# Attention kernel in float32: groups of two tiles of m instead of three, scores from x as loaded, half of y copied across the partitions

### Which function is being tuned?

```python
# x: (2, 64, 96, 96) float32, so B=2, C=64, N=96*96=9216; all weights 64x64, biases 64
def _gn(v, G=32, eps=1e-5):            # 32 groups of 2 channels
    g = v.reshape(B_, G, C_ // G, H_, W_)
    m = jnp.mean(g, axis=(2, 3, 4), keepdims=True)
    s = jnp.var(g, axis=(2, 3, 4), keepdims=True)
    return ((g - m) / jnp.sqrt(s + eps)).reshape(v.shape)

def _L0_conv_ref(frame, ...):
    x = conv1x1(frame, theta_w, theta_b).reshape(B, Cc, N).transpose(0, 2, 1)
    y = conv1x1(frame, phi_w, phi_b).reshape(B, Cc, N)
    scores = jnp.einsum('bnc,bcm->bnm', x, y)
    attn = jax.nn.softmax(scores, axis=1)          # over n, for every m
    z = jnp.einsum('bnm,bmc->bnc', attn, x)
    z = z.transpose(0, 2, 1).reshape(B, Cc, H, Wd)
    return conv1x1(z, W_w, W_b)

return x + _L0_conv_ref(_gn(x), ...)
```

### What does the change do?

G goes from 3 to 2, so a batch has 36 groups and the kernel 72; each group still has 9 steps. The scores read x as loaded (`raw`) instead of the normalised `g`: the mean drops out of the softmax over n, and `y` is multiplied by `rstd` when it is read from PSUM. The passes that made `g` are gone, and `raw` of the second batch is loaded straight from memory. `acc` is no longer filled with x: the first group of a batch adds its z to `raw`. `y` and `v` of a group are made with both halves of the partitions; each half makes half of `y`, and two copies by DMA (`copy_y`) bring it to the other half.

```diff
-G = 3
+G = 2
+V_AT, V_STEP, Y_AT = 192, 512, 256
...
+            def copy_y(t):
+                parity = t % 2
+                sp.wait_ge(yv_read, 2 * t + 1)
+                for h in range(2):
+                    own, other = slice(h * C, (h + 1) * C), slice((1 - h) * C, (2 - h) * C)
+                    sp.dma_start(y[other, parity, OWN:GM], y[own, parity, 0:OWN]).then_inc(y_copied[parity], 16)
...
+            def load_raw(j):
+                sp.wait_ge(scores_made, UNITS * SWAP + G * j + G)
                 for h in range(2):
+                    sp.dma_start(raw[h * C:(h + 1) * C, j, :], x_halves[1, h, :, j, :]).then_inc(raw_loaded[j], 16)
...
                     if t and j == 0:
-                        pe.wait_ge(yv_read, 2 * t + 2)
+                        pe.wait_ge(yv_read, 2 * t + 1)
+                        pe.wait_ge(y_copied[t % 2], 32 * ((t + 1) // 2))
                 for r in range(2):
                     rows = slice(r * C, (r + 1) * C)
                     for half in range(2):
+                        m0 = (b * P + half * C + r * OWN) % GM
                         last = nc.tensor.matmul(
                             ring[half * C:(half + 1) * C, place_in, r * HALF:(r + 1) * HALF],
-                            y[rows, t % 2, b, half * C:(half + 1) * C], g[rows, j, :], start=True, stop=True)
+                            y[rows, t % 2, m0:m0 + C], raw[rows, j, :], start=True, stop=True)
...
+            def make_yv(t, place_in):
+                parity = t % 2
+                pe.wait_ge(group_ready, t)
+                for b in range(G):
+                    rows = slice(b * C, (b + 1) * C)
+                    for half in range(2):
+                        m0 = b * P + half * C
+                        last = nc.tensor.matmul(
+                            ring[half * C:(half + 1) * C, place_in, V_AT + b * V_STEP:V_AT + b * V_STEP + C],
+                            x_group[rows, parity, m0:m0 + C], WX_T[rows, :], start=True, stop=True)
+                last_of_row = [None, None]
+                for half in range(2):
+                    for r in range(2):
+                        rows = slice(r * C, (r + 1) * C)
+                        m0 = half * OWN + r * OWN // 2
+                        at = r * HALF + Y_AT
+                        last_of_row[r] = nc.tensor.matmul(
+                            ring[half * C:(half + 1) * C, place_in, at:at + OWN // 2],
+                            A_T[rows, :], x_group[rows, parity, m0:m0 + OWN // 2], start=True, stop=True)
...
+                    nc.vector.tensor_scalar(y[:, parity, 0:OWN].rearrange("p (r n) -> p r n", r=2), y_made,
+                                            y_b, scale, ALU.add, ALU.mult).then_inc(yv_read, 1)
...
+                if group == GROUPS:
+                    dve.wait_ge(out_stored[at], 32)
+                if group % GROUPS == 0:
+                    ins = nc.vector.tensor_tensor(acc[:, at, :], z_place(c), raw[:, at, :], ALU.add)
...
-            normalise(g[:, 0, :], acc[:, 0, :], 0).then_inc(g0_ready, 1)
...
-            pool.wait_ge(rstd_made, 1)
-            for j in range(1, NCH):
-                normalise(g[:, j, :], acc[:, j, :], 0).then_inc(g_ready, 1)
...
-                if t == SWAP:
-                    for j in range(NCH):
-                        n = NCH + j
-                        pool.wait_ge(stage_loaded, 32 * (n + 1))
-                        pool.wait_ge(scores_made, UNITS * SWAP + G * j + G)
-                        normalise(g[:, j, :], stage[:, :], 1).then_inc(g_ready, 1)
```

More of the change, by code:

```diff
@@ L44, in attention_kernel @@
     GM = G * P
+    OWN = GM // 2
     SWAP = GROUPS - 1
@@ L58, in attention_kernel @@
         probs = sb("probs", [P, SLOTS, G, CHUNK])
-        g = sb("g", [P, NCH, HALF])
+        raw = sb("raw", [P, NCH, HALF])
         acc = sb("acc", [P, NCH, HALF])
         v_scaled = sb("v_scaled", [P, 2, NCH, G, C])
-        y = sb("y", [P, 2, G, P])
+        y = sb("y", [P, 2, GM])
         v = sb("v", [P, 2, G, C])
@@ L106, in attention_kernel @@
         stage_loaded = sem("stage_loaded")
-        acc_loaded = [sem(f"acc_loaded{j}") for j in range(NCH)]
+        raw_loaded = [sem(f"raw_loaded{j}") for j in range(NCH)]
         out_stored = [sem(f"out_stored{j}") for j in range(NCH)]
@@ L120, in attention_kernel @@
         stat_step = sem("stat_step")
-        g0_ready = sem("g0_ready")
-        g_ready = sem("g_ready")
         group0_ready = sem("group0_ready")
         group_ready = sem("group_ready")
-        y_full = sem("y_full")
-        v_full = sem("v_full")
+        row0_full = sem("row0_full")
+        row1_full = sem("row1_full")
         yv_read = sem("yv_read")
+        y_copied = [sem(f"y_copied{k}") for k in range(2)]
         scores_made = sem("scores_made")
@@ L185, in _ @@
                 js = slice(k * LOAD, (k + 1) * LOAD)
-                sp.dma_start(acc[0:C, js, :], x_halves[0, 0, :, js, :]).then_inc(x0_loaded[k], 16)
+                sp.dma_start(raw[0:C, js, :], x_halves[0, 0, :, js, :]).then_inc(x0_loaded[k], 16)
             def load_group(batch, t, parity):
@@ L207, in store @@
                                  acc[h * C:(h + 1) * C, j, :]).then_inc(out_stored[j], 16)
-            def reload(c):
-                j = c % NCH
-                sp.wait_ge(out_stored[j], 32)
+            def load_raw(j):
+                sp.wait_ge(scores_made, UNITS * SWAP + G * j + G)
                 for h in range(2):
-                    sp.dma_start(acc[h * C:(h + 1) * C, j, :], x_halves[1, h, :, j, :]).then_inc(acc_loaded[j], 16)
+                    sp.dma_start(raw[h * C:(h + 1) * C, j, :], x_halves[1, h, :, j, :]).then_inc(raw_loaded[j], 16)
             def turn(t):
                 if t + 2 < TG:
-                    sp.wait_ge(v_full, t + 1)
-                    sp.wait_ge(y_full, t + 1)
+                    sp.wait_ge(row0_full, t + 1)
+                    sp.wait_ge(row1_full, t + 1)
                     load_group((t + 2) // GROUPS, t + 2, t % 2)
                 if t == SWAP - 1:
-                    for n in range(NCH + 1):
+                    for n in range(NCH):
                         if n:
@@ L224, in turn @@
                         load_stage(n)
-                if t == SWAP:
-                    for n in range(NCH + 1, 2 * NCH):
-                        sp.wait_ge(g_ready, n - 1)
-                        load_stage(n)
+                        if n == PREPARE + 1:
+                            copy_y(t + 1)
                 for j in range(NCH):
+                    if t == SWAP:
+                        load_raw(j)
+                    if j == PREPARE and t < TG - 1 and t != SWAP - 1:
+                        copy_y(t + 1)
                     if GROUPS <= t < GROUPS + 2:
@@ L233, in turn @@
                             store(c)
-                        if c >= 1 and (c - 1) // NCH == SWAP:
-                            reload(c - 1)
             turns(turn)
@@ L260, in scores @@
                 if b == 0:
[L261 to L265, removed]
+                    if t == GROUPS:
+                        pe.wait_ge(raw_loaded[j], 32)
                     if t == 0 and j == 0:
@@ L313, in second_products, with make_first_yv @@
                 last.then_inc(z_done, 1)
[L315 to L322, removed]
+            def make_first_yv():
+                pe.wait_ge(group0_ready, 1)
+                lower, upper = x_group[0:C, 0, :], x_group[C:P, 0, :]
                 for b in range(G):
@@ L325, in make_yv @@
                         m0 = b * P + half * C
-                        last_v = nc.tensor.matmul(ring[half * C:(half + 1) * C, place_in, b * C:(b + 1) * C],
+                        last_v = nc.tensor.matmul(ring[half * C:(half + 1) * C, 0, b * C:(b + 1) * C],
                                                   lower[:, m0:m0 + C], WX_T[0:C, :], start=True, stop=True)
-                        if b == 0:
-                            last_y = nc.tensor.matmul(ring[half * C:(half + 1) * C, place_in, HALF:HALF + GM],
-                                                      A_T[C:P, :], upper, start=True, stop=True)
@@ L331, in make_yv @@
-                last_y.then_inc(y_full, 1)
-                last_v.then_inc(v_full, 1)
+                for half in range(2):
+                    for part in range(2):
+                        m0 = (half + part) % 2 * OWN
+                        at = HALF + part * OWN
+                        last_y = nc.tensor.matmul(ring[half * C:(half + 1) * C, 0, at:at + OWN],
+                                                  A_T[C:P, :], upper[:, m0:m0 + OWN], start=True, stop=True)
+                last_v.then_inc(row0_full, 1)
@@ new lines, in make_first_yv @@
+                last_y.then_inc(row1_full, 1)
+            def make_yv(t, place_in):
[9 more added lines that the diff above has]
+                last_of_row = [None, None]
+                for half in range(2):
+                    for r in range(2):
```

(35 more changed lines are left out.)

### What did one profiled run look like?

The page is one execution under the profiler, slowest core; times in us unless marked ns, Lnnn a source line. Parts: engine busy times, 40 slices in busy tenths (PEclk is TensorE's granted clock), DMA queues, the critical chain, the costliest instruction groups (busy, mean ns, idle before and its releaser), DMA issues.

```text
span 2313.4 us, 49420 instructions
## 1 busy us (share of the span) xinstructions
PE 2278.1 (98%) x21520; PEld 1268.4 (55%) x21520; DVE 1914.0 (83%) x2166; ACT 1485.5 (64%) x2642; POOL 275.2 (12%) x214
## 2 busy tenths in 40 slices
PE   5999999999999999999999999999999999999999
PEld 1355555555555555555445555555555555555554
DVE  7888888888888888889878888888888888888884
ACT  5666666666666666666656666666666666666662
POOL 3100011000100010001410001000100011000100
PEclk9999999999999999999999999999999999999999
DMA  2000000000000000001130000000000000000001
GB/s 58 5 5 5 8 5 5 5 8 5 5 5 9 5 5 5 5 13 46 41 86 5 8 5 5 5 8 5 5 5 5 8 5 5 5 8 5 1 1 42
DMA packets 16426, 26.95 MB, mean 12 GB/s; under 512 B 3105, under 2 KB 9265, under 8 KB 16209
## 3 DMA queue, kind: packets, MB, share of 16 engines
q1 hardware_dynamic: 15504, 22.43, 3.7%
q10 hardware_dynamic: 624, 1.18, 0.2%
q0 software_dynamic: 80, 0.18, 0.0%
HBM read 19.06 MB, written 4.72 MB: 10 GB/s over the span
## 4 chain that ended last, share of the span: by engine, by line
PE 93%; issue 3%; DVE 1%; POOL 1%; DMA 0%; ACT 0%; SPq 0%; POOLq 0%
PE ring L273 46%; PE zbank L282 45%; PE ring L282 1%; POOL g L561 1%; DVE neg_max L475 1%; PE ring L326 1%; DMA acc<-x 0%; ACT probs L395 0%; PE ring L329 0%; POOL v_scaled L583 0%; DVE bn L515 0%; SPq L186 0%; PE ring L335 0%; DVE acc L467 0%; DVE y L438 0%
## 5 line engine op out<-in xcount | busy, mean ns | idle before, releaser
L395 ACT ACTIVATE probs<-ring,neg_max 128x1024 f32<-128x1024 f32 x1296 | 1433.5, 1111 | 790.1 <-DVE neg_max L475 790.1
L475 DVE TENSOR_REDUCE neg_max<-ring 128x1 f32<-128x1024 f32 x1296 | 1510.2, 1218 | 75.7 <-PE ring L273 74.7
L273 PE MATMUL ring<-g,y 64*64 64x512 f32 x10368 | 1342.1, 591 | 6.8 <-ACT probs L395 5.0
L282 PE MATMUL zbank<-probs,v_scaled 64*64 64x512 f32 x10128 | 1329.1, 590 | 5.6 <-POOL v_scaled L583 5.6
L273 PEld LDWEIGHTS ring<-g,y 64*64 64x64 f32 x10368 | 621.6, 133 | 528.6 <-issue 264.9
L282 PEld LDWEIGHTS zbank<-probs,v_scaled 64*64 64x64 f32 x10128 | 632.1, 133 | 457.7 <-issue 259.3
L470 DVE TENSOR_TENSOR acc<-zbank,acc 128x512 f32<-128x512 f32 x413 | 285.5, 691 | 245.2 <-PE zbank L282 242.9
L583 POOL TENSOR_TENSOR v_scaled<-v,factor 128x192 f32<-128x192 f32 x144 | 161.8, 1151 | 1953.9 <-DVE factor L500 1953.9
L395 ACT ACTIVATION_READ_ACCUMULATOR probs<-ring,neg_max 128x1 f32 x1296 | 252.3, 195 | 0.0
L561 POOL TENSOR_SCALAR x_group<-x_group,mean,rstd 128x384 f32<-128x384 f32 x47 | 77.3, 1645 | 6.7 <-DVE rstd L443 6.7
L450 DVE TENSOR_SCALAR y<-ring,made_weights 128x384 f32<-128x384 f32 x48 | 29.7, 618 | 28.3 <-PE ring L329 28.2
(11 more groups left out here) (47 smaller groups left out, 97.1 us busy)
## 6 DMA issues: line engine op xcount, KB each, us to landing
x_group<-x SPq DMA_DIRECT2D x96, 96.0 KB, 2.5
stage<-x SPq DMA_DIRECT2D x36, 128.0 KB, 2.7
out<-acc SPq DMA_DIRECT2D x36, 128.0 KB, 2.3
acc<-x SPq DMA_DIRECT2D x18, 128.0 KB, 2.7
acc<-x SPq DMA_DIRECT2D x3, 384.0 KB, 10.0
acc<-x ACTq DMA_DIRECT2D x3, 384.0 KB, 8.6
v_scaled<-narrow_weights POOLq DMA_DIRECT2D x1, 112.2 KB, 6.6
wide_sb<-wide_weights POOLq DMA_DIRECT2D x1, 64.5 KB, 8.6
```

The lines of the kernel that those rows point to most:

```text
L273: last = nc.tensor.matmul(ring[half * C:(half + 1) * C, place_in, r * HALF:(r + 1) * HALF], y[rows, t % 2, b, half * C:(half + 1) * C], g[ ...
L282: last = nc.tensor.matmul(z_place(c)[h * C:(h + 1) * C, :], v_scaled[rows, group % 2, j, b, :], probs[rows, c % SLOTS, b, h * HALF:(h + 1) ...
L395: nc.scalar.activation(probs[:, (NCH * t + j) % SLOTS, b, :], ring[:, slot("scores", t, k), :], ACT.Exp, bias=neg_max[:, t % 2, k:k + 1], ...
L475: nc.vector.tensor_reduce(neg_max[:, t % 2, k:k + 1], ring[:, slot("scores", t, k), :], AX.X, ALU.max, negate=True).then_inc(max_taken, 1)
```

### How fast was the old version?

| | before |
|---|---|
| measured, median of 3 runs | 2314.55 us (2314.15 to 2315.26) |
| the profiled execution | 2315.22 us, span 2313.4 us |
| PE busy | 2278.1 us (98%) x21520 |
| DVE busy | 1914.0 us (83%) x2166 |
| ACT busy | 1485.5 us (64%) x2642 |
| POOL busy | 275.2 us (12%) x214 |
| PE share of the chain that ended last | 93% |
| mean granted clock of TensorE | 0.998 |

### Did it help?

The edit hardly moved the run time (+0.2%).

| | before | after |
|---|---|---|
| measured, median of 18 runs each | 2314.43 us | 2319.05 us (2317.67 to 2320.49) |
| ratio | | 1.002, interval 1.0013 to 1.0028 |
| span of the profiled execution | 2313.4 us | 2318.4 us |
| PE busy | 2278.1 us (98%) | 2282.1 us (98%) |
| PEld busy | 1268.4 us (55%) | 802.2 us (35%) |

PEld are TensorE's weight loads, which run beside its matmuls. The change costs 4.6 us, a fifth of a per cent, where 49 were forecast.

The account below looks back on a forecast made before the run. TensorE was taken to set the pace. From 2314.5 us, +50 for joins and slots, +8 for y and v, +3 for statistics, -5.6 for the g wait and -4.5 for filling gave 2365; predicted 2363 us, range 2326 to 2402.

Parts of the forecast that it names:

- TensorE bounds the kernel and its floor stays: Ordinary steps: TensorE sets the pace, the products keep their number, and a step becomes 2 x 1.717 = 3.43 us.
- the extra z additions leave VectorE 0.25 us a step: VectorE in each step: addition 0.69 us, gap 0.17 and two maxima 2.32 leave 0.25 us; steady steps should just fit.
- the joins: Group's end: 0.74 us between two maxima, about 0.4 ahead, 72 times instead of 48; a stall near 0.25 us.
- the slot behind y and v: Step 5: y and v take a ring slot, two units need slots only two back; about 0.43 us in all.
- the kernel before loses nothing in its groups but 0.35 us each for making y and v: Old groups: each making of y and v was put at 0.35 us; no other loss per group was counted.
- The 24 more makings: Groups: 24 more makings of y and v at 0.35 us each add 8 us.
- the g passes at the change of batch: Change of batch: the wait of 5.6 us for v_scaled behind these passes goes.
- the term of 3 us: Change of batch: statistics delay VectorE and add 3 us.
- filling the pipe with 20 units instead of 30: Start of the kernel: filling, paced by VectorE, has fewer units and no first g; 4.5 us saved.
- The strongest way to the other side: VectorE's slack absorbs the joins, slots come free in time: 2308 us; chance of faster by over 0.2% was 0.08.

### Why was the forecast wrong?

**The main cause.** TensorE's matmuls for scores and products are the same in number, and they set 2224.7 us of either kernel (432 steps of 5.15 us, 648 of 3.433). What changed is the rest, and its parts nearly cancel. Worked out from the starts of the steps in the two traces:

| us | before | after | change |
|---|---|---|---|
| lost per ordinary group, times groups that make y and v | 0.645 x 47 = 30.3 | 0.537 x 71 = 38.1 | +7.8 |
| change of batch, over two ordinary groups | 10.5 | 11.9 | +1.4 |
| start, filling and emptying of the pipe (remainder) | 47.9 | 43.7 | -4.2 |
| span over 2224.7 | 88.7 | 93.7 | +5.0 |

The kernel is 4.6 us slower because 24 more groups pay a fixed loss that is only a sixth smaller per group, 7.8 us, and the shorter pipe gives back about half of it. The change of batch comes out nearly even, but only because two large parts cancel there: x as loaded saves about 9 us of it, and with the shorter steps the second batch's statistics cost about 10 more. (Its +1.4 us is no more than the 1.4 us by which the profiled execution lies above the median, so its sign is not shown.)

**Where the forecast's 46 us too many are.** It added up to 51 us, and the span grew by 5.0. Joins that cost nothing are 18 us of the difference; a loss of 0.295 us in each of the 47 old groups, which it didn't know of, is 14; the wait for a PSUM slot behind the making of y and v, 0.43 us instead of 0.29, is 10; making y and v, 0.35 us instead of 0.25 in the new kernel, is 7; 1 is rounding. The change of batch, put 4 us too low, goes the other way.

**That TensorE bounds the kernel and its floor stays: right.** A step of two tiles takes 3.43 us, as worked out.

**That the extra z additions leave VectorE 0.25 us a step and that it just fits: right in kind.** The gaps are 0.22 and 0.17 us. VectorE is busy 162 us longer and none of it shows in an ordinary step.

**That the joins (the small operations that join maxima and sums at a group's end) would cost a wait of 0.25 us in each of 72 groups: wrong, and the largest error.** Counted from the start of a group's last step, the z addition behind them should have ended at about 8.7 us, where its bank is wanted at 8.58. It ended at 8.20, 0.38 us before. 0.17 us of this is where the clock starts: in the kernel before, the first maximum comes 1.28 us after the step's scores, and with two tiles 1.11 us. Another 0.1 us is the two join operations ahead of the addition, taken at 0.4 us and 0.3 long (1022.34 to 1022.64). And the durations of VectorE operations were added, while the next one starts up to 0.08 us before the end of the last (1025.22 + 1.22 = 1026.44, but the addition starts at 1026.36), and where VectorE is behind, the gap of 0.17 us before a maximum shrinks to 0.06 (1022.64 + 0.68 = 1023.32, the maximum starts at 1023.38). The 0.17 us at the start belongs to the offset between the two row halves of TensorE: in the kernel before, the lower 64 rows start a unit 0.2 us ahead of the upper ones; in the kernel after, all start within 0.02 us. With groups of two and y made by the upper rows alone, the addition and the maximum keep 0.25 and 1.11 us too, and the time is 2318.79 us, no different; so it isn't the shared y that brings them, but that each group's wait for the slot lets the halves meet. That last step is read from the traces (the halves are 0.2 us apart before that wait and together behind it) and wasn't varied by itself.

**That the slot behind y and v would cost 0.43 us in 72 groups: right mechanism, size off.** y and v take one of three slots, so the next two units wait for a slot only two units back. The forecast's numbers give 0.29 us for the second of them (free at 4.96 + 0.11 us, wanted at 4.78); its other 0.14 us, which it doesn't work out, is presumably the first one's, and that one waits hardly at all: the step in which y and v are made takes 3.68 us, where 3.43 and about 0.23 us for y and v make 3.66. The second costs 0.29 us in the trace too, 0.24 of waiting and 0.05 because the second pass follows the first after 0.48 us instead of 0.43; that it equals the forecast's 0.29 is partly luck. With that unit issued behind half of the second products the time fell by 6.9 us to 2312.15, and the step by 0.12 us: the z addition, delayed by the reads of y and v, frees its bank 0.98 us after the step's start, and the slot had come free at 1.10 us. So two waits end within 0.12 us of each other, and removing one is worth no more than that distance.

**That the kernel before loses nothing in its groups but 0.35 us each for making y and v: wrong, the second largest error.** Its matmuls waited 5.0 us for ScalarE in all, so no loss per group was taken off. It loses 0.645 us a group. All of y is made by the upper 64 rows, 0.64 us, while the lower rows need 0.35 us for v. Only these 0.35 us show in the step of y and v; the other 0.295 shows in the second step of the next group, where the lower half waits and the upper catches up. The join seemed to cause it, since it holds the slot there. But with the join two maxima later in the kernel before, that step lost nothing, the step that makes y and v and the one behind it lost 0.295 us more, and the time stayed (2313.51 against 2314.48 us). The 24 more makings, booked at 8 us besides 50 us of waits, are with their waits the whole difference between the groups: 0.537 x 71 - 0.645 x 47 = 7.8 us. Work and wait lie over each other: with all of y left to the upper rows at groups of two (0.43 us of work instead of 0.21) the group still takes 31.43 us, because what sets it is the moment at which the slot comes free. That a shared y would shorten the groups of three is to be expected from this, but was not run.

The Trainium skill, in "TensorE: Matmul & The Clock Gate", Part 3 on packing small matmuls, says that matmuls start and end strictly in program order. This case disagrees on the starts for matmuls in different row halves (the ends in a profile are modelled): in the kernel before, y stands behind the first matmul of v in the program, and its first record starts at 1029.17 us, when eight records of v, of two tiles, have started since 1028.96. "TensorEngine Tiling (Array Packing)", Key Properties, in the Trainium skill, says that tiles operate independently; that is what the traces show.

**That the g passes at the change of batch would give back 5.6 us and the statistics cost 3: wrong in the balance.** The 5.6 us of waiting went, but the change of batch costs 11.9 us instead of 10.5. With groups of three and x as loaded it cost 1.5 us, and that kernel took 2306.89 us, 7.5 less than before. With groups of two a step is 3.43 us, shorter than the cycle of the one stage buffer, about 4.0 us from one bn_stats to the next: the load (2.7 us from issue to landing), 0.69 us of bn_stats, and the rest between them. With two buffers the group in which the statistics are taken fell from 37.68 to 32.24 us and the time to 2313.30. With the second batch's statistics left out both groups at the change were ordinary and the time was 2308.42 us. So the term of 3 us had the load of the one buffer at nothing (5.7 us by the time) and the rest, VectorE's work and the making of mean and rstd, at 3 us where 4.9 are left.

**That filling the pipe with 20 units instead of 30 gives 4.5 us: right in size.** The 4.2 us are a remainder, which holds start and emptying too. The part of it that was ascribed to the missing first pass over g isn't borne out: with x as loaded and groups of three the first scores start at 24.25 us instead of 23.89.

**The range.** It ended at 2326 us. The strongest way to the other side, VectorE absorbing the joins and the slots free in time, was put at 2308 us. The joins were absorbed; the slot was not (0.29 x 71 = 21 us), the old groups' hidden loss of 14 us went, and the change of batch came 4 us dearer: 2308 + 21 - 14 + 4 = 2319 us.

So x as loaded brought 7.5 us, and smaller groups took 12.2: 7.8 for the groups and 10.4 at the change of batch (11.9 - 1.5), less some 5 to 6 us of start, filling and emptying.

### To carry to other kernels

A cost that is paid once per group must be read as the length of a whole group over its ordinary steps, not as the one step in which it seems to lie: the rest may show elsewhere, under another name. Where two halves of an engine run beside each other, as TensorE's row halves did here, the busier one's work is the cost, and moving a wait that only lets it catch up gains nothing. Before a step is made shorter, go through every single buffer whose cycle fitted the old step; the stage buffer here cost 5.7 us that two buffers gave back.

### What did the runs show of the hardware?

- The upper and lower 64 rows of TensorE run through their own matmuls: with 64x64 tiles one half was up to 0.75 us ahead of the other, across the border between scores and products, and stayed so for whole groups, until one half had more work or both had to wait.
- When a unit of scores had to wait for its slot, its second pass came 0.48 us after the first instead of 0.43: 0.05 us on top of the wait.
- VectorE's operations in a row start closer than they last: a bn_stats of 0.68 us and an addition of 0.67 us started 0.60 and 0.59 us ahead of the next one.
